# Sigmoid scales in registers, and the last row projected from rows that stay on the chip

## What was changed

Two parts. The first: the 16 sigmoid scales are copied into one row, loaded once into registers of ScalarE, and each sigmoid takes its scale from a register in place of a column of `alpha_s`. The second, for the last row only: PV's rows stay in `o_sb`. PE spreads each head's denominator over the head's eight rows by a product with a 0/1 matrix; VectorE adds the guard, inverts and multiplies; PE projects straight from `o_sb` with the rows of Wo loaded in that order (the other rows zero). The first eight heads are projected ahead of the last sigmoid. The last sigmoid and all behind it is done in two halves of the tokens.

```diff
+    row = np.arange(P)
+    of_head = row[row % RQ < HD]
+    c[of_head // RQ * RQ + HD, C_DEN + of_head] = 1.0
...
+        wo_rows = q_hi[:, 0:HALVES, 0:D].bitcast(F32)
+        den_of = q_lo[:, 0, 0:P].bitcast(F32)
...
+        PARTS = 2
+        TP = TC // PARTS
+        BK_Y, BK_DEN, BK_T = 0, 2, 4
...
+            def load_projection_rows():
+                sp.wait_ge(t_zero, 1)
+                sp.dma_start(den_of, consts[:, C_DEN:C_DEN + P]).then_inc(t_sel, 16)
+                for half in range(HALVES):
+                    for q in range(QPH):
+                        for g in range(G):
+                            to, of = R * g + RQ * q, HD * (half * UNITS + q * G + g)
+                            sp.dma_start(wo_rows[to:to + HD, half, :], woT[of:of + HD, :]).then_inc(t_wo, 16)
...
-            store_heads(LAST, 1)
-            load_denominators(LAST)
-            load_heads(LAST)
-            store_reciprocals(LAST)
-            load_reciprocals(LAST)
-            store_out(LAST)
-            sp.wait_ge(c_st, B * 16 + STORE_CREDIT)
-            sp.wait_ge(b_rst, B * 16)
+            sp.wait_ge(c_st, LAST * 16 + STORE_CREDIT)
+            sp.dma_start(xc[:, :, :], x1_d[LAST]).then_inc(c_lx, 16)
+            out_last = out[LAST].rearrange("(p t) d -> p t d", t=TC)
+            for part in range(PARTS):
+                sp.wait_ge(t_out, part + 1)
+                sp.dma_start(out_last[:, tokens(part), :], xc[:, tokens(part), :]).then_inc(c_st, 16)
...
+            def spread_denominators(half, part, bank):
+                cols = columns(part) if half == 1 else slice(0, L)
+                nc.tensor.matmul(ps[:, bank, cols], den_of, o_sb[:, half, cols], start=True, stop=True).then_inc(t_den, 1)
+            def project_rows(half, part):
+                for t in range(TC)[tokens(part)]:
+                    mm = nc.tensor.matmul(ps[:, BK_Y + part, P * t:P * (t + 1)], o_sb[:, half, P * t:P * (t + 1)],
+                                          wo_rows[:, half, :], start=False, stop=(half == 1 and t + 1 == TP * (part + 1)))
+                return mm
...
+                        if end and s == LAST_DEN:
+                            pe.wait_ge(b_o, b * HALVES + 1 + COPY_CREDIT)
+                            pe.wait_ge(c_z, b)
+                            pe.wait_ge(t_sel, 16)
+                            spread_denominators(0, 0, BK_A)
...
-                    pe.wait_ge(b_sig, b * UNITS_ROW + (half + 1) * UNITS)
+                    if end:
+                        pe.wait_ge(b_sin, B * SETS_ROW + SET_CREDIT)
+                        pe.wait_ge(t_wo, H * 16)
+                        pe.wait_ge(t_on, 1)
+                        for part in range(PARTS):
+                            fill_bias(BK_Y + part, 0)
+                            project_rows(0, part)
                     for t in range(TC if end else TC - 1):
+                        if t == 0 or (end and t == TP):
+                            pe.wait_ge(b_sig, b * UNITS_ROW + (half + 1) * UNITS + t // TP)
                         attend(half, 1, t)
...
-            pe.wait_ge(c_on, B)
-            for s in range(OUT_FROM, OUT_FROM + TC):
-                heads_product(s)
-            pe.wait_ge(c_n, B)
-            for s in range(X2_T_FROM, X2_T_FROM + TC):
-                x2_transposed(s)
-            pe.wait_ge(c_c, B)
-            for s in range(X2_FF_FROM, X2_FF_FROM + TC):
-                x2_feed_forward(s)
+            pe.wait_ge(b_o, B * HALVES + COPY_CREDIT)
+            for part in range(PARTS):
+                spread_denominators(1, part, BK_DEN + part)
+            for part in range(PARTS):
+                pe.wait_ge(t_on, part + 2)
+                project_rows(1, part).then_inc(t_y, 1)
+            for part in range(PARTS):
+                fill_bias(BK_A + part, 1)
+            for part in range(PARTS):
+                pe.wait_ge(t_n, part + 1)
+                for t in range(TC)[tokens(part)]:
+                    mm = transpose(BK_T + part, hc, t)
+                mm.then_inc(t_t, 1)
+            for part in range(PARTS):
+                pe.wait_ge(t_c, part + 1)
+                for t in range(TC)[tokens(part)]:
+                    mm = nc.tensor.matmul(ps[:, BK_A + part, P * t:P * (t + 1)], hc[:, t, :], wf[:, :],
+                                          start=False, stop=(t + 1 == TP * (part + 1)))
+                mm.then_inc(t_ff, 1)
...
+            nc.gpsimd.memset(wo_rows, 0.0).then_inc(t_zero, 1)
             row(LAST, False, False, True, last=True)
-            row_work(B, False, True, False, True)
+            for var, rs, guarded, done in ((var_12[:, 1], rs_12[:, 1], t_yvar, t_yrs), (var_x2, rs_x2, t_xvar, t_xrs)):
+                for part in range(PARTS):
+                    pool.wait_ge(guarded, part + 1)
+                    nc.gpsimd.tensor_tensor(rs[:, tokens(part)], var[:, tokens(part)], mhalf[:, 0:TP], ALU.pow).then_inc(done, 1)
...
+            scales = [act.alloc_register(f"sigmoid_scale_{h}") for h in range(H)]
+            def load_scales():
+                act.wait_ge(s_scale, 1)
+                act.reg_load(scales, scale_row[0:1, :].bitcast(mybir.dt.int32))
...
-                    act.activation(acc[:, u, :], acc[:, u, :], ACT.Sigmoid,
-                                   scale=alpha_s[:, h, NF - 1:NF]).then_inc(b_sig, 1)
+                    act.activation(acc[:, u, :], acc[:, u, :], ACT.Sigmoid, scale=scales[h]).then_inc(b_sig, 1)
+            def last_sigmoids(b, half):
+                sigmoids(b, half, range(1, UNITS - 1))
+                u = UNITS - 1
+                act.wait_ge(b_fma, b * ADDS_ROW + half * ADDS_HALF + last_addition(u) + SINE_CREDIT)
+                for part in range(PARTS):
+                    cols = slice(TC * L // PARTS * part, TC * L // PARTS * (part + 1))
+                    act.activation(acc[:, u, cols], acc[:, u, cols], ACT.Sigmoid,
+                                   scale=scales[half * UNITS + u]).then_inc(b_sig, 1)
...
-            x2_tanh(B)
+            row(LAST, False, False, last=True)
+            for part in range(PARTS):
+                act.wait_ge(t_t, part + 1)
+                act.activation(hc[:, tokens(part), :], by_token(BK_T + part)[:, tokens(part), :], ACT.Copy).then_inc(t_c, 1)
+            for part in range(PARTS):
+                act.wait_ge(t_ff, part + 1)
+                act.activation(hc[:, tokens(part), :], by_token(BK_A + part)[:, tokens(part), :], ACT.Tanh).then_inc(t_th, 1)
...
+            nc.vector.tensor_copy(scale_row[:, :], alpha_s[0:1, :, NF - 1]).then_inc(s_scale, 1)
...
+            def invert_spread(n, bank, cols):
+                dve.wait_ge(t_den, n)
+                nc.vector.tensor_scalar(rc[:, cols], ps[:, bank, cols], 1e-10, None, ALU.add).then_inc(t_eps, 1)
+                dve.wait_ge(t_eps, n)
+                nc.vector.reciprocal(rc[:, cols], rc[:, cols]).then_inc(t_inv, 1)
+            def normalise_rows(n, half, cols):
+                dve.wait_ge(t_inv, n)
+                nc.vector.tensor_tensor(o_sb[:, half, cols], o_sb[:, half, cols], rc[:, cols], ALU.mult).then_inc(t_on, 1)
+            def projection_stats(part):
+                dve.wait_ge(t_y, part + 1)
+                stats(st_y[:, tokens(part)], by_token(BK_Y + part)[:, tokens(part)], TP).then_inc(t_yst, 1)
+                dve.wait_ge(t_yst, part + 1)
+                moments(mv_12[:, 1, tokens(part)], st_y[:, tokens(part)], TP).then_inc(t_ymv, 1)
+                dve.wait_ge(t_ymv, part + 1)
+                guard(var_12[:, 1, tokens(part)], mv_12[:, 1, tokens(part), 1]).then_inc(t_yvar, 1)
+            def add_projection(part):
+                ts = range(TC)[tokens(part)]
+                dve.wait_ge(t_yrs, part + 1)
+                for t in ts:
+                    last = nc.vector.scalar_tensor_tensor(out=hc[:, t, :], in0=by_token(BK_Y + part)[:, t, :], scalar=mv_12[:, 1, t, 0:1],
+                                                          in1=gb_bc[:, 0, :], op0=ALU.subtract, op1=ALU.mult)
+                last.then_inc(t_z, 1)
+                dve.wait_ge(c_lx, B * 16)
+                dve.wait_ge(t_z, part + 1)
+                for t in ts:
+                    last = nc.vector.scalar_tensor_tensor(out=xc[:, t, :], in0=hc[:, t, :], scalar=rs_12[:, 1, t:t + 1],
+                                                          in1=xc[:, t, :], op0=ALU.mult, op1=ALU.add)
+                last.then_inc(t_x2, 1)
+                dve.wait_ge(t_x2, part + 1)
+                stats(st_y[:, tokens(part)], xc[:, tokens(part)], TP).then_inc(t_xst, 1)
+                dve.wait_ge(t_xst, part + 1)
+                moments(mv_x2[:, tokens(part)], st_y[:, tokens(part)], TP).then_inc(t_xmv, 1)
+                dve.wait_ge(t_xmv, part + 1)
+                guard(var_x2[:, tokens(part)], mv_x2[:, tokens(part), 1]).then_inc(t_xvar, 1)
+            def normalise_last(part):
+                dve.wait_ge(t_xrs, part + 1)
```

(116 more changed lines are left out.)

## The program it belongs to

```python
def ffn(x):                      # x: (16, 512, 128)
    return tanh(x @ W1 @ W2 @ W3 + bias)

def attn(x):                     # 16 heads of 8 features
    q, k, v = heads(x @ Wq.T + bq), heads(x @ Wk.T + bk), heads(x @ Wv.T + bv)
    sim = q @ k.T / sqrt(8) / (abs(temperature) + 0.1)
    scores = sum(alpha[h, f] * sin(2 * pi * sim / FREQS[f] + phi[h, f]) for f in range(5))
    w = sigmoid(scores)
    w = w / (w.sum(-1) + 1e-10)
    out = (w @ v) @ Wo.T + bo
    return layernorm(out) * gamma + beta

x = x + 0.5 * ffn(layernorm(x))
x = x + attn(layernorm(x))
x = x + 0.5 * ffn(layernorm(x))
```

## Where the time went without the edit

| what | value |
|---|---|
| time, median of 3 runs | 2993.26 us (2991.98 to 2994.55) |
| the profiled execution's own time, its span | 2992.89 us, 2991.1 us |
| ScalarE busy | 2901.9 us (97%) |
| VectorE busy | 2736.1 us (91%) |
| PE matmul busy | 2142.3 us (72%) |
| sines (L1116), 128x1536 mostly | 2305.5 us, x1728 |
| sigmoids (L1125), 128x2048 | 490.9 us, x256, 1991 ns mean of one |
| additions (L1490), with and without `acc` as source | 1749.7 + 593.9 us, 2344 and 2340 ns mean of one |
| chain of waits | ACT 59%, issue 22%, DVE 10%, PE 5%, DMA 2%, SP queue 2% |
| stretch 2500 to 2680 us | ACT busy 179.51 us, DVE 164.75 us, PE 130.02 us of 180 |
| stretch 2930 to 2991.1 us | ACT busy 21.64 us, DVE 21.50 us, PE 19.17 us of 61.1 |

### Profiler output for the unedited kernel

The page is one execution under the profiler, slowest core; times in us unless marked ns, Lnnn a source line. Parts: engine busy times, 40 slices in busy tenths (PEclk is TensorE's granted clock), DMA queues, the critical chain, the costliest instruction groups (busy, mean ns, idle before and its releaser), DMA issues.

```text
span 2991.1 us, 31091 instructions
## 1 busy us (share of the span) xinstructions
PE 2142.3 (72%) x8457; PEld 1092.1 (37%) x8457; DVE 2736.1 (91%) x2393; ACT 2901.9 (97%) x2101; POOL 257.3 (9%) x371
## 2 busy tenths in 40 slices
PE   6677777777777777777777777777777777776763
PEld 4333333343333343333343333433333433333331
DVE  8799999999999999999999999999999999889884
ACT  6899999999999999999999999999999999999994
POOL 3010001001010010001001010010101000010000
PEclk7899999999999999999999999999999999999996
DMA  4474455654455654455644555544456544556320
GB/s 112 126 151 92 112 114 112 128 117 91 109 121 105 137 106 93 107 117 122 126 101 97 111 112 125 132 89 109 109 105 139 111 98 106 116 109 125 77 65 21
DMA packets 101119, 325.97 MB, mean 109 GB/s; under 512 B 38219, under 2 KB 39378, under 8 KB 78546
## 3 DMA queue, kind: packets, MB, share of 16 engines
q1 hardware_dynamic: 71938, 240.80, 33.3%
q0 software_dynamic: 28704, 84.44, 16.4%
q10 hardware_dynamic: 432, 0.20, 0.0%
HBM read 216.22 MB, written 103.55 MB: 107 GB/s over the span
## 4 chain that ended last, share of the span: by engine, by line
ACT 59%; issue 22%; DVE 10%; PE 5%; DMA 2%; SPq 2%; ACTq 1%; POOL 0%; DVEq 0%; POOLq 0%
ACT sins L1116 44%; ACT acc L1125 12%; DVE acc L1490 9%; PE ps L745 4%; ACT L1125 1%; ACT L1116 1%; DMA kt<-k_image 1%; SPq L508 1%; ACTq L1114 1%; DMA k_image<-k_sp 1%; SPq L470 0%; PE ps L667 0%; PE ps L662 0%; ACT hc L1131 0%; ACT wa L1138 0%
## 5 line engine op out<-in xcount | busy, mean ns | idle before, releaser
L1116 ACT ACTIVATE sins<-ps 128x1536 f32<-128x1536 f32 (+1 forms) x1728 | 2305.5, 1521 | 32.6 <-PE ps L745 26.6
L745 PE MATMUL ps<-qt,kt 128*128 128x512 f32 x5120 | 1683.4, 439 | 551.5 <-ACT sins L1116 507.6
L1490 DVE SCALAR_TENSOR_TENSOR acc<-acc,ratio,sins 128x2048 f32<-128x2048 f32 x768 | 1749.7, 2344 | 3.7 <-ACT sins L1116 3.7
L745 PEld LDWEIGHTS ps<-qt,kt 128*128 128x128 f32 x5120 | 852.3, 193 | 1289.0 <-ACT sins L1116 1157.2
L1490 DVE SCALAR_TENSOR_TENSOR acc<-sins,ratio 128x2048 f32<-128x2048 f32 x256 | 593.9, 2340 | 143.6 <-ACT sins L1116 143.3
L1125 ACT ACTIVATE acc<-acc,alpha_s 128x2048 f32<-128x2048 f32 x256 | 490.9, 1991 | 0.4
L753 PE MATMUL ps<-acc,v_s 128*32 128x512 f32 x2296 | 306.4, 639 | 163.5 <-ACT acc L1125 163.2
L753 PEld LDWEIGHTS ps<-acc,v_s 128*32 128x32 f32 x2296 | 56.3, 116 | 380.6 <-ACT acc L1125 262.2
L1003 POOL DMA_DIRECT2D q_image<-q_hi x60 | 34.8, 580 | 1464.1 <-DMA kt<-k_image 1407.2
L673 PE MATMUL ps<-hTa,wqk 128*128 128x256 f32 x120 | 48.6, 521 | 95.6 <-DVE xk L1289 95.6
L1006 POOL DMA_DIRECT2D k_image<-k_sp x180 | 100.7, 567 | 3.8 <-issue 3.8
(11 more groups left out here) (147 smaller groups left out, 705.3 us busy)
## 6 DMA issues: line engine op xcount, KB each, us to landing
qt<-q_image SPq DMA_DIRECT2D x504, 320.0 KB, 5.9
q_image<-q_hi POOLq DMA_DIRECT2D x60, 640.0 KB, 12.2
kt<-k_image SPq DMA_DIRECT2D x252, 128.0 KB, 6.7
k_image<-k_sp POOLq DMA_DIRECT2D x192, 128.0 KB, 15.6
q_image<-q_lo POOLq DMA_DIRECT2D x30, 640.0 KB, 13.0
oT_scratch<-o_sb SPq DMA_DIRECT2D x256, 16.0 KB
hc<-oT_scratch SPq DMA_DIRECT2D x16, 256.0 KB, 2.7
xc<-x_scratch SPq DMA_DIRECT2D x16, 256.0 KB, 2.7
```

The lines of the kernel that those rows point to most:

```text
L745: mm = nc.tensor.matmul(ps[:, (s % SETS) * BANKS_SET + i, :], kt[:, slot, a, P * kb:P * (kb + 1)], qt[:, slot, f, :], start=True, stop=True)
L1116: act.activation(ring[:, at:at + hi - lo, :], ps[:, bank:bank + hi - lo, :], ACT.Sin, scale=-TWO_PI_DOWN).then_inc(b_sin, 1)
L1490: ins = nc.vector.scalar_tensor_tensor(out=acc[:, unit, :], in0=before, scalar=ratio[:, h, f - 1:f], in1=sins[:, m % SINS, :], op0=ALU.mul ...
```

## On the chip

New time over old: 0.9868, so faster.

| | time, median (runs) | against before, 95% interval |
|---|---|---|
| before | 2993.91 us (2991.98 to 2995.96, 4 runs) | |
| after | 2954.19 us (2951.64 to 2957.35, 4 runs) | 0.9868 (0.9851 to 0.9885) |

The change takes 39.7 us off, 1.3%. The profiled executions used here have spans of 2991.1 us (before) and 2955.5 us (after); the latter is the slowest of the four runs of after, so their difference is 35.6 us.

The account below looks back on a forecast made before the run. The prediction took ScalarE, busy 97% of the span, to set the time outside the tail. From 2993.3 us it took 23 for sigmoids and 16 for the tail, added 1 for new work: about 2955 us, 2945 to 2967 in 8 of 10.

Parts of the forecast that it names:

- ScalarE sets the time and VectorE's slack takes a shorter sigmoid: Outside the tail: ScalarE busy 97%, VectorE 91% with some 15 us idle in 180, so shorter sigmoids pass into the time.
- The sigmoids give 0.09 us each, 23 us: All 256 sigmoids on ScalarE: scale from a register instead of a tensor, 0.09 us less each, 23 us together.
- The tail gives 16 us: From the last sigmoid's end to the kernel's end, 39.9 us before: three pieces shrink, 16 us saved together.
- From the copy of PV's rows to the normalised heads: In the tail, 14.9 us of mostly small transfers become two rounds on PE and VectorE, about 8 us; 7 saved.
- From there to the last store's issue: End of the tail: 18.7 us become about 12 by overlapping token halves and bias fills off the path; 7 saved.
- half of PV goes ahead of the last sigmoid's end, 1.8 us saved: Start of the tail: PV behind the last sigmoid takes 3.6 us; half of it goes ahead, saving 1.8 us.
- The added work costs about 1 us: Added 17 loads, a memset and 16 register loads, all with slack: about 1 us more.
- The way to a slower kernel: Register-scale activations wait until the one before drains: sigmoids 0.1 us longer each, +26 us, about 3003 us; slower given 0.03.

## Review

### Why the prediction was right, and where a term was off

The main cause of the gain: each of the 256 sigmoids read its scale through a per-partition pointer into a tensor, which cost 92 ns apiece (1991 ns with it, 1899 with the scale in a register), on the engine that sets the time. Registers alone took the kernel from 2993.62 to 2966.07 us. The new tail alone took it to 2980.85 us. Together the two are 40.4 us; the change as a whole measured 39.7 (2993.91 to 2954.19), against a forecast of 38 (to 2955). That the total came within 1 us is partly luck: the sigmoids brought more than the 23 us forecast and the tail less than the 16, and the two misses offset each other.

**ScalarE sets the time and VectorE's slack takes a shorter sigmoid.** Right. In the changed kernel VectorE's idle time ahead of each head's first addition fell from 143.6 to 118.9 us (117.2 with the registers alone), while ScalarE's idle time ahead of the sines stayed at about 30 us. In the other direction it works too: with a second pointer operand on each sigmoid the time rose by 21.6 us and that idle time of VectorE grew to 163.8 us.

**The sigmoids give 0.09 us each, 23 us.** Right in size and in cause. Their busy time fell by 23.5 us, and the registers alone brought 27.6 us, with an interval of 21 to 31. The forecast took the 0.09 us from two 512-column activations, one with a bias from a tensor and one without; these also differ in their function (Identity and Copy), so they did not settle it by themselves. That a scale costs as much, and a second operand as much again, is shown by the series 1899, 1991, 2084 ns for no, one and two pointer operands. The spacing before, forecast from 13.35 us for seven as 1.91 us, is 1.89: a run of seven holds six spacings and one full duration. The difference of 0.09 us is not touched by that. The Trainium skill, in ScalarE: Activation LUTs, section What ACT_TABLE_LOAD costs, puts each pointer operand at about 93 ns; these numbers agree.

**The tail gives 16 us.** It gave 13.3 in the trace and 12.8 as a part alone. Two of its three terms were right, as read from one trace of each kernel. From the copy of PV's rows to the normalised heads 7.4 us were saved, where 7 had been forecast: the round trip of stores and loads was 14.9 us long, and two rounds of spread, guard, reciprocal and product are 7.5. From there to the last store's issue 18.7 us became 11.9 (2941.52 to 2953.44), 6.8 saved where 7 had been forecast; to the end of the span it was 7.2.

**The mis-sized term: half of PV goes ahead of the last sigmoid's end, 1.8 us saved.** It lost 1.3 us instead. Two things were overlooked. First, PE's own order: ahead of those products stand two bias fills and the projection of the first eight heads, 2.1 us of PE, queued behind the products that wait for the half's seventh sigmoid, and they ran from 2928.07 to 2930.20 while the last sigmoid ended at 2928.92. PV then took its full 3.6 us in one piece. With that projection put behind PV alone, PV ended 2.8 us after the last sigmoid in place of 5.0, and the tail took 24.0 us in place of 26.6; 2.1 of these 2.6 us come from PV, and 0.5 from a later projection that ran at a granted clock of 1.00 in place of 0.50. Second, even then only about 0.8 us goes ahead: half of PV takes 1.8 us, but between the end of the first half-sigmoid and that of the second lie only some 0.9 us (two of them take 1.99), and no more than that can be hidden. The term should have read 0.9 at best, and minus 1.3 with the order as written.

**The added work costs about 1 us.** Right as far as it can be told. The register load shows, and most of it is made up for. Behind the copy of the transposed second row, where the registers are loaded, ScalarE stands idle for 3.44 us in the changed kernel and 2.70 us with the registers alone, where the next sine followed at once before. The sines behind that copy, in the timelines of the changed kernel, of the one with the registers alone and of before:

```profile
71.33 2.79 ACT L1229 ACTIVATE sins<-ps 128x1536 f32<-128x1536 f32 x2 [3.44 <-issue]
```

```profile
67.42 2.79 ACT L1124 ACTIVATE sins<-ps 128x1536 f32<-128x1536 f32 x2 [2.70 <-issue]
```

```profile
64.22 5.49 ACT L1116 ACTIVATE sins<-ps 128x1536 f32<-128x1536 f32 x4
```

But from the first table load for the sines to the table load ahead of the first sigmoids it takes 99.3 us with the registers alone and 100.0 before: that part of the first row waits for PE several times, for up to 5.7 us, and the lost time can be made up for there. It is not made up for in every kernel: the changed kernel takes 100.3 us for this stretch, where the new last row alone, without the register load, takes 99.1. So between nothing and somewhat over 1 us is left of the 3 us. The Trainium skill, in Runtime: NRT & Kernel Launch, section Instruction fetch mechanics, gives about 200 ns a register for the loads that the runtime adds to a kernel. Sixteen would be an estimated 3.2 us by that, and the 2.7 to 3.4 us of idle time seen here lie around it.

**What the forecast did not have:** about 3 us at the very start, seen in the three kernels with the new tail. Their first sine table load starts at 29.8 to 30.5 us; in the three without it, before among them, at 27.1 to 27.4 us. The section on what was not expected has the rows. It is a loss inside the 12.8 us that the last row alone brought; in that kernel 1.9 us of it are left at the first sigmoids, whose table load starts at 128.89 us in place of 127.04.

**The way to a slower kernel,** a register scale that stops an activation from overlapping the one before it, did not happen: two neighbours started 1.80 us apart at a duration of 1.90, which leaves the same overlap of about 0.1 us as with the pointer (1.89 at 1.99).

### What to carry to other kernels

On an engine that sets the time, look at what each instruction reads beside its data: an activation with a scale or bias from a column took about 0.09 us longer for each such operand at both widths seen here (512 and 2048 columns), and a scale that is the same for all partitions can go to a register. When a last wave is split to let its successor start early, two bounds must be worked out first: the part that goes ahead can be no longer than the last piece of what it waits for, and whatever the in-order engine has queued in front of it comes off first. Work that is put ahead of a wait to fill idle time should be held against the moment at which that wait ends; here it was better placed behind, beside the reciprocals.

### What was not expected of the hardware

The first row's setup ran on a slower PE in the three kernels with the new tail, though the code of that setup is the same. Up to about 10.5 us they run alike: four 128x128 products take 1.06 us at 8.89 us in before and at 8.81 us in after. The bias fill and the eight products of the first row's feed-forward, in the timelines of PE of before and then of after:

```profile
10.67 0.50 PE L662 MATMUL ps<-bias_r,ones_r 2*128 2x512 f32 x1
...
11.10 1.16 PE L667 MATMUL ps<-wf,acc 128*128 128x128 f32 x8
```

```profile
11.55 0.79 PE L725 MATMUL ps<-bias_r,ones_r 2*128 2x512 f32 x1
...
12.27 2.08 PE L730 MATMUL ps<-wf,acc 128*128 128x128 f32 x8
```

The eight products take 2.08 us in place of 1.16. In the tail of the kernel before, eight products of the same shape also take 2.08 us. The windows of PE there, and then in after around these products (columns: us, PE busy and instructions, granted clock, DMA share, GB/s):

```profile
2970.00:2973.00 3.00, 2.78 (x9) 0.50 0.00 0
```

```profile
12.00:14.00 2.00, 2.00 (x9) 1.00 0.00 0
```

In the tail the granted clock reads 0.50, the lower of the two levels (1.2 GHz), so 2.08 us is the duration at that level; but in the first 16 us it reads 1.00 in every kernel, whatever the durations, and in after up to 24 us, so the rows can't confirm it there. In after, PE sat idle for 1.06 us just before, while the load of Wo, 2.7 us long in place of 1.8, came in. With the last row alone there was no such wait and the eight took 2.08 us all the same, and with the registers alone there was a wait of 0.27 us and they took 1.16. So the late load is not what it hangs on. What the runs don't separate: in the three slower kernels the table of constants that the setup loads from is 128 columns wider in HBM, and their programs are longer. Three kernels on each side, with one trace each, are few; whether the change brings this about, and by which of its parts, or chance does is open.

A reciprocal on VectorE took 0.55 us for 64 columns, 1.75 for 256 and 3.35 for 512, about 6.25 ns a column ((3.35 - 1.75) / 256), where guard and product on the same 256 columns took 0.42 us each. Inverting after the spread means eight equal copies of each denominator; it was still the cheaper way, since 3.5 us of reciprocals stand against a round trip that was 7.4 us longer in all.
